# Loads split around the Laplacian, polynomial and matrix powers as units of the merges, rows and masks in a merge level

**Profile.** One profiled execution on the slowest core, in us unless ns is written; L12 is line 12 of the kernel. 1 busy time (PEld: TensorE's weight loads), 2 busy tenths in 40 slices (PEclk: granted clock), 3 DMA queues, 4 the chain that ended last, 5 costly groups with the idle time before them and its releaser, 6 DMA issues. The chain is left out here.

```text
span 4151.4 us, 77402 instructions
## 1 busy us (share of the span) xinstructions
PE 2843.8 (69%) x21043; PEld 2136.5 (51%) x21043; DVE 3157.0 (76%) x18105; ACT 864.7 (21%) x3720; POOL 1218.4 (29%) x5211
## 2 busy tenths in 40 slices
PE   4778778777776666665558667748496446769694
PEld 3666666666654545444448434425353225646662
DVE  4888888888888888888873788899999548942463
ACT  1212222222223333333320001001010002321201
POOL 1554555555555555555550111000000000000000
PEclk8555555555555555555555778879798668889868
DMA  1000000000000000000011000000000000000001
GB/s 59 2 2 2 2 2 2 2 2 2 2 2 2 1 2 1 1 1 1 1 55 32 1 1 1 1 1 0 0 1 0 0 0 0 0 0 0 0 1 41
DMA packets 23019, 23.83 MB, mean 6 GB/s; under 512 B 3024, under 2 KB 21328, under 8 KB 22096
## 3 DMA queue, kind: packets, MB, share of 16 engines
q1 hardware_dynamic: 22608, 19.17, 1.4%
HBM read 14.97 MB, written 4.19 MB: 5 GB/s over the span
## 5 line engine op out<-in xcount | busy, mean ns | idle before, releaser
L373 PE MATMUL h_sums<-h_P,ones 128*128 128x60 f32 (+3 forms) x1020 | 315.3, 404 | 244.3 <-DVE h_P L559 165.8
L831 PE MATMUL d_acc<-d_h,U 128*128 128x512 f32 x1024 | 471.4, 604 | 0.0
L381 PE MATMUL h_axp<-h_XV,ident 128*128 128x64 f32 x1018 | 337.2, 435 | 184.4 <-POOL h_XV L425 184.4
L354 PE MATMUL h_sums<-h_parts,ones 128*128 128x19 f32 (+2 forms) x1020 | 315.5, 399 | 188.0 <-DVE h_parts L512 163.0
L373 PEld LDWEIGHTS h_sums<-h_P,ones 128*128 128x128 f32 x1020 | 255.0, 310 | 304.9 <-issue 304.9
L362 PE MATMUL h_axp<-h_XV,x 128*128 128x4 bf16 x11514 | 388.5, 169 | 17.0 <-DVE h_CX L523 16.5
L354 PEld LDWEIGHTS h_sums<-h_parts,ones 128*128 128x128 f32 x1020 | 256.7, 312 | 273.9 <-DVE h_parts L512 234.1
L381 PEld LDWEIGHTS h_axp<-h_XV,ident 128*128 128x128 f32 x1018 | 254.4, 310 | 267.4 <-DVE h_y L597 218.3
L411 POOL TENSOR_TENSOR h_root<-urow,h_halves 128x1 f32<-128x1 f32 x510 | 278.1, 545 | 380.2 <-DVE urow L564 380.2
L362 PEld LDWEIGHTS h_axp<-h_XV,x 128*128 128x128 bf16 x11514 | 362.6, 105 | 33.9 <-DVE h_CX L523 25.4
L831 PEld LDWEIGHTS d_acc<-d_h,U 128*128 128x128 f32 x1024 | 188.8, 195 | 202.2 <-issue 202.2
(11 more groups left out here) (566 smaller groups left out, 6975.9 us busy)
## 6 DMA issues: line engine op xcount, KB each, us to landing
cut<-in_c_cut SPq DMA_DIRECT2D x1, 4608.0 KB, 14.0
x<-in_x SPq DMA_DIRECT2D x16, 256.0 KB, 4.3
out<-x SPq DMA_DIRECT2D x16, 256.0 KB, 3.6
adj<-in_adj SPq DMA_DIRECT2D x1, 1024.0 KB, 5.2
below<-in_c_below SPq DMA_DIRECT2D x1, 1024.0 KB, 7.3
neps<-in_c_neps SPq DMA_DIRECT2D x1, 1024.0 KB, 8.4
UT<-in_c_ramp SPq DMA_DIRECT2D x1, 1024.0 KB, 10.3
same<-in_c_same SPq DMA_DIRECT2D x1, 448.0 KB, 9.9
```

What stands on the lines that cost most here:

```text
L354: nc.tensor.matmul(PS1[:, lo:hi], m.ones[:], parts[:, lo:hi], start=True, stop=True).then_inc(sums_ready, 1)
L373: nc.tensor.matmul(PS2[:, :, T1 * c0:], m.ones[:], P2[:, :, c0:, :].rearrange("p i c t -> p i (c t)"), start=True, stop=True).then_inc(pv_ ...
L381: nc.tensor.matmul(sides(PSE), m.ident[:, r:r + 1].broadcast_to([P, P]), sides(XV[:, cr, 0:2 * RIGHT]), start=True, stop=True).then_inc(ro ...
L831: i = nc.tensor.matmul(acc, m.mixT[:, c, r * P:(r + 1) * P], src[:, :, c, :], start=False, stop=(c == C - 1), skip_group_check=True)
```

**Timings so far.**

| | us |
|---|---|
| median of three runs | 4145.84 (4143.9 to 4145.85) |
| profiled execution, its own time | 4153.18 |
| its span, first to last instruction | 4151.4 |
| busy in the span: PE, DVE, POOL, ACT | 2843.8, 3157.0, 1218.4, 864.7 |

**Computes.**

```
h = x @ fc_in_w.T + fc_in_b
w_eff = w * clip(d, 0, 1) @ w.T
repeat 8: h = h + (1/8) * (0.5 * sigmoid(alpha) * (adj @ h - h) + h @ w_eff - h + x)
x = layernorm(x + h)
```

**Change tried.** Four things are done.

1. Only `adj`, the identity, `L0_gnn_w` and `L0_gnn_d` are loaded by `load_everything`; SP issues the other loads in `build_laplacian` and waits for them at its end.
2. `build_laplacian` keeps only the forming of the step's feature matrix (now `mixF`). The polynomial's rounds, the transposes into `G` and `gT`, the eight matrix powers and their transposes become units at the head of `Diffusion`'s list, with costs and budgets of their own. ScalarE's copies move with them. The polynomial lies in the memory of `h`.
3. TensorE makes each of the two broadcast rows of a level with one matmul instead of four.
4. Masks, weights and penalties of a level are worked out once for a row of up to 512 elements (`live`, `z2`, and the penalty added to `drow` itself), instead of for each of four blocks. The diff shows this for the levels 256 and 512; the smaller ones do the same with one instruction for all blocks.

```diff
+        urgent = [(m.adj[:], chunked(dram["adj"])), (m.ident[:], dram["c_ident"])]
...
+            (urgent if name == "L0_gnn_w" else pairs).append((m.w[name][:], dram[name]))
...
+            (urgent if name == "L0_gnn_d" else pairs).append((m.w[name][:], dram[name].unsqueeze(1)))
...
-                load_everything(nc, pairs)
-                build_laplacian(nc, m)
+                load_everything(nc, urgent)
+                build_laplacian(nc, m, pairs)
...
+        @block.sync
+        def _(sp):
+            for dst, src in rest:
+                sp.dma_start(dst, src).then_inc(loaded, 16)
+            sp.wait_ge(loaded, 16 * len(rest))
...
-            grow(0)
-            grow(1)
             pe.wait_ge(diag_ready, 1)
...
-            for t in range(2, T_STEPS):
-                grow(t)
...
+            nc.scalar.activation(m.mixF[:], pp[:, 1, 0:P], ACT.Copy, scale=DT).then_inc(mix_taken, 1)
+            act.wait_ge(mix_taken, 2)
...
@@ read_tridiagonal: TensorE
-            pe.wait_ge(alpha_ready, 4)
-            for k in range(T_STEPS):
-                if k:
-                    pe.wait_ge(u_ready, k)
-                for r in range(C):
-                    for c in range(C):
-                        t = nc.tensor.matmul(ups[:, r:r + 1], m.mixT[:, c, r * P:(r + 1) * P], u[:, c, k:k + 1],
-                                             start=(c == 0), stop=(c == C - 1))
-                t.then_inc(ups_ready, 1)
...
@@ read_tridiagonal: GpSimd
+            pool.wait_ge(alpha_ready, 4)
...
@@ class Diffusion
-    COST = {T_STEPS + 1: 0.7, T_STEPS: 1.1}
-    BUDGET = (28, 34, 36, 42, 50, 66, 92, 140, 10000)
+    BUDGET = (32, 38, 39, 47, 59, 80, 118, 168, 10000)
...
+        for t in range(T_STEPS):
+            self.units += [(2.0, "poly", t, q, 0) for q in range((t + 1) // 3 + 1)] + [(8.5, "power", t, 0, 0)]
+        self.units += [(1.0, "coefficients", q, 0, 0) for q in range(3)] + [(1.0, "powers", 0, 0, 0)]
+        for g in range(B // GROUP):
+            self.units += [(0.7, "turn", g, 0, r) for r in range(C)]
+            self.units += [(1.1 if k == T_STEPS else 5.0, "step", g, k, r) for k in range(T_STEPS, -1, -1) for r in range(C)]
...
+            pe.wait_ge(self.taken, max(n - 1, 0) + 1)
...
+            elif kind == "power":
+                for row in range(C):
+                    for c in range(C):
+                        i = nc.tensor.matmul(bank[:, row:row + 1], m.mixT[:, c, row * P:(row + 1) * P], self.u[:, c, a:a + 1],
+                                             start=(c == 0), stop=(c == C - 1))
...
+            elif kind == "turn":
+                if a == 0 and r == 0:
+                    pe.wait_ge(m.x_loaded, 16 * B)
...
@@ merge_levels: TensorE
-                    for c in range(C):
-                        t = nc.tensor.matmul(rows[:, q, c * V:(c + 1) * V], m.ones[:] if size >= P else m.same[:, l, :],
-                                             diag[:, q, c * V:(c + 1) * V], start=True, stop=True)
+                    t = nc.tensor.matmul(rows[:, q, 0:C * V], m.ones[:] if size >= P else m.same[:, l, :], diag[:, q, 0:C * V],
+                                         start=True, stop=True)
...
@@ merge_levels: VectorE, levels 256 and 512
+                blocks_at = range(0, C * P, W)
...
-                    for c in range(C):
-                        t = v.tensor_reduce(k("mx", c), big[:, at[c]:at[c] + W], AX.X, ALU.max)
+                    for a in blocks_at:
+                        t = v.tensor_reduce(k("mx", a // P), big[:, a:a + W], AX.X, ALU.max)
...
+                    for a in blocks_at:
+                        t = v.tensor_scalar(live[:, a:a + W], zabs[:, a:a + W], R(a // P), k("mx", a // P), ALU.mult, ALU.is_gt)
+                    do(t)
+                    for a in blocks_at:
+                        v.scalar_tensor_tensor(z2[:, a:a + W], zsq[:, a:a + W], R(a // P), live[:, a:a + W], ALU.mult, ALU.mult)
+                do(v.tensor_scalar(BG, LV, -BIG, BIG, ALU.mult, ALU.add))
...
+                do(v.tensor_tensor(D, D, BG, ALU.add))
...
-                do(v.scalar_tensor_tensor(part(pen), part(work), 0.0, part(liveM), ALU.is_gt, ALU.mult))
...
-                do(v.tensor_scalar(part(pen), part(pen), -BIG, BIG, ALU.mult, ALU.add))
+                do(v.tensor_scalar(part(pen), part(work), 0.0, BIG, ALU.is_le, ALU.mult))
...
-                v.tensor_scalar(part(pen), part(liveM), -BIG, BIG, ALU.mult, ALU.add)
                 do(v.tensor_tensor(K("gap"), K("gap"), K("nl"), ALU.mult))
-                v.tensor_tensor(part(dist), part(dist), part(pen), ALU.add)
...
-                v.tensor_tensor(part(dist), part(dist), part(pen), ALU.add)
                 dve.wait_ge(root_out, roots)
...
+                v.tensor_tensor(Z, Z, LV, ALU.mult)
...
-                do(v.tensor_tensor(part(work), part(work), part(z2), ALU.mult))
+                    for c in range(C):
+                        t = v.tensor_tensor(work[:, c, 0:W], work[:, c, 0:W], zrow[:, at[c]:at[c] + W], ALU.mult)
+                    do(t)
```

More of the change, by code:

```diff
@@ L111, in _ @@
             t.then_inc(transposed, 1)
-            pe.wait_ge(poly_taken, 1)
+            pe.wait_ge(mix_taken, 1)
             pe.wait_ge(seeded, 2)
             nc.tensor.matmul(pp[:, 1, 0:P], wTd[:], wT[:], start=True, stop=False)
[L115 to L130, removed]
-            grow(0)
-            grow(1)
+            nc.tensor.matmul(pp[:, 1, 0:P], m.ident[:], keep[:], start=False, stop=True).then_inc(mix_ready, 1)
             pe.wait_ge(diag_ready, 1)
@@ L152, in _ @@
             nc.scalar.activation(wT[:], pp[:, 0, 0:P], ACT.Copy)
[L153 to L169, removed]
+            nc.scalar.activation(wTd[:], pp[:, 0, 0:P], ACT.Identity, scale=dcl[:]).then_inc(mix_taken, 1)
+            act.wait_ge(mix_ready, 1)
+            nc.scalar.activation(m.mixF[:], pp[:, 1, 0:P], ACT.Copy, scale=DT).then_inc(mix_taken, 1)
+            act.wait_ge(mix_taken, 2)
         @block.gpsimd
@@ L797, in __init__, with coefficients_of @@
         self.share, spent, level = [[] for _ in LEVELS], 0.0, 0
-        for n, (g, k, r) in enumerate(self.units):
-            cost = self.COST[k] if k in self.COST else 5.3
-            if spent + cost > self.BUDGET[level]:
+        for n, unit in enumerate(self.units):
+            if spent + unit[0] > self.BUDGET[level]:
                 level, spent = level + 1, 0.0
             self.share[level].append(n)
-            spent += cost
+            spent += unit[0]
+    def coefficients_of(self, t, q):
+        return 3 * q, min(t + 1, 3 * q + 2)
@@ L910, in _ @@
                     for j in range(w):
-                        t = nc.tensor.transpose(ps[:, c, j * P:(j + 1) * P], (work if size >= P else z2)[:, g + j, (c - g) * P:(c - g + 1) * P],
+                        t = nc.tensor.transpose(ps[:, c, j * P:(j + 1) * P], (work if size >= P else pen)[:, g + j, (c - g) * P:(c - g + 1) * P],
                                                 m.ident[:])
@@ new lines, in _ @@
+                do(v.tensor_scalar(BG, LV, -BIG, BIG, ALU.mult, ALU.add))
+                if flat:
+                    v.tensor_reduce(K("sumz"), cut(z2), AX.X, ALU.add)
+                else:
+                    for a in blocks_at:
+                        v.tensor_reduce(k("sumz", a // P), z2[:, a:a + W], AX.X, ALU.add)
+                do(v.tensor_tensor(D, D, BG, ALU.add))
+                if flat:
+                    do(v.tensor_tensor(part(dist), cut(drow), wide(m.d[:]), ALU.subtract))
+                    do(v.tensor_tensor(part(work), part(dist), every((order if fold else m.ramp[:, 0])[:, 0:W]), ALU.add))
@@ L993, in _ @@
[L993 to L1006 removed]
+                        t = v.tensor_scalar(dist[:, c, 0:W], drow[:, at[c]:at[c] + W], m.d[:, c:c + 1], None, ALU.subtract)
```

213 lines of the change are left out of this document (104 added, 109 removed).

**Estimate beforehand.** VectorE was taken to bound the merges, with idle waits at the load, polynomial, powers and rows; the reduction was unedited. 40.7 + 48.1 + 14.3 + 19.0 = 122.1 us off 4145.84 gave 4023.7, range 4009 to 4042 with the overrun.

**Outcome.** New time over old: 0.9705, so faster.

| | before | after |
|---|---|---|
| median of four runs each, us | 4145.78 (4143.9 to 4145.85) | 4026.55 (4024.99 to 4027.25) |
| ratio, 95% interval | | 0.9705 (0.9693 to 0.9717) |
| profiled execution, its span, us | 4153.18, 4151.4 | 4026.71, 4024.9 |

The kernel is 119.2 us faster; 122.1 were forecast, and 4026.55 lies 2.9 above the forecast time and inside the range. One thing has to be known to read the numbers: the stage that applies the reflectors, which the change does not touch, takes 114 us in some executions of one program and 118 to 120.5 in others, and the first profile of the kernel before had 120.4, so small differences are read here from stages of the profiles and not from medians.

What follows compares the result with a forecast made beforehand.

Steps and rivals of the forecast that it cites:

- Loads and polynomial: Ahead of the reduction: Laplacian runs beside the remaining loads, without the polynomial; loads end last; 40.7 us off.
- Powers: Reading of the tridiagonal matrix: the stage ends without waiting for the matrix powers; 48.1 us off.
- Rows: Merges: one matmul per row shortens VectorE's wait for the rows; 14.3 us off.
- Masks: Merges, VectorE: masks worked out on rows instead of blocks; 19.0 us off, mostly in levels 512 and 256.
- the forecast's row: Last merge level, VectorE: a waiting instruction starts 0.71 us after the one before, an independent one 0.61.
- Moved work: Merges: moved units cost nothing, covered by ScalarE's wait at the square root; 105 of 183 us used.
- the rival of overrunning shares: Levels 16 and 64: TensorE becomes the bound and gives back 6 to 18 us; 4030 to 4042; chance 0.14.
- The loads overlapped: Against the rival that transfers hold up the Laplacian: 17.9 instead of 40.7 us saved, 4046.5; chance 0.04.
- the 402 of that rival: Merges: TensorE's clock never rises in the steps, costing 402 us beyond cover; 4426; chance 0.03.

Runs made afterwards that it cites:

- e6: Changed kernel with the six large constants issued first among the 32 loads beside the Laplacian; 4024.36 us.
- the second profile: The kernel before, unchanged, profiled once more; 4145.18 us.
- e5: Changed kernel with the matrix powers formed again while the tridiagonal matrix is read, as before; 4073.57 us.
- e10: Changed kernel with an unneeded wait between each two of the four weighted sums of an update; 4052.92 us.
- e9: Changed kernel with the budget of level 64 raised from 80 to 98; 4034.81 us in a single execution.
- e4: Changed kernel with the masks of a level as four blocks again, rows still by one matmul; 4047.55 us.
- e7: Changed kernel with extra unused 512-column products on TensorE between a level's share and its transposes; 4020.88 us.
- e11: e7 with more extra products laid closer, also after the last products, and the large constants loaded first as in e6; 4011.66 us.
- e1: Kernel before with only the loads split, the polynomial left in the Laplacian's block; 4129.11 us.

**Why the prediction was right.**

**Loads and polynomial.** Right in mechanism and size: 29.70 for the Laplacian's end (29.7), `below` issued at 19.12 (19.3), the memset at 33.15 (33.4). That the loads would end last is shown by the wait of 3.45 and by e6, which takes it away. The first instruction at 6.94 (6.9) is in part luck. The forecast has `adj` land last, at 6.4; it landed at 5.84, since its 5.2 us already hold the 0.43 of its issue, and the last of the four to land was the small `L0_gnn_d`, at 6.48, 4.2 us after its issue: SyncE's queue waited for it. Some 1.8 us of the first profile's excess over its median lay in this stage, against what the forecast took: with the second profile the term is 39.2.

**Powers.** 47.1 to 47.4, within the bounds given (46 to 48.5), and e5 gives it back alone. VectorE's idle time at the stage's end fell by 49.05 - 1.00 = 48.05, as the sum had it; its own work there took 0.3 longer.

**Rows.** 14.7 to 15.0. In the first five levels the wait is 0.74 to 1.30 (1.1), in level 64 2.16 (1.85), in the widest 3.86, 3.15 and 3.76 (3.6): the count of instructions ruled below 128 columns and the columns above, as the sum had it.

**Masks.** 18.4 for 19.0. Level 512's stretch came out at 13.1 as added up. The price of a wait came out in e10 as 0.12, near the 0.10 of the forecast's row and not at nothing.

**Moved work.** VectorE waits for none of it. The tightest level had 76.5 of 81.2 us taken (77.8 of 80.9). The rest of the estimate was too high: over the first eight levels ScalarE's wait fell by 182.9 - 102.4 = 80.5 us, where the units were put at 105, and level 16, put at a margin like level 64's, had 10.2 us left. e9 shows that a fuller share would have been paid for nearly one for one, so the rival of overrunning shares was a matter of 4.7 us.

**What was mis-sized** is the "nothing" for the rest of the merges: the tails grew by 2.6 to 2.9 us, the largest part of the 3.5 to 5.0 by which the two sums fall short of 122.1. The forecast calls the wait for the rows "the one real wait of VectorE for TensorE"; in the same kernel VectorE also waits 18.9 us (19.1 in the second profile) for the products after the transposes, 14.1 of them in the last level, where the stretch of the earlier trace rows had already ended. So this wait had no term. That the medians differ by 119.2, nearer to 122.1 than either sum, is luck: the 0.6 to 2.1 us between them lie outside the edited stretches. The clock was up 8.3 us after the last level's first transpose, instead of 2.8 and 3.4 in the two profiles of the kernel before. e4 shows that the masks aren't the cause, e7 and e11 that the tails follow the clock and are shorter than in any other run where it was up throughout. Why the clock rose some 5 us later with the changed units stays open. The last tail is 20.7 to 20.9 us in the three profiles with the old units (e1 among them) and 22.7 to 23.4 in all nine with changed units and no wide extra products, whether the loads, the rows, the masks or the powers are put back. It isn't how long TensorE had been idle: in e5 the last level's share had ended 145 us before the square root, in e9 82, in the changed kernel 69, and the tail was 22.7 to 22.9 in all three.

**The rivals.** The loads overlapped, no share overran, and the steps had the full clock: their 512-column instructions took 596 ns in the mean, e7's extra ones at 1.00 took 592. The clock did show itself, at the tails, with 2.9 us against the 402 of that rival.

**What to carry to other kernels.**

Add up a change by the stretches of the chain that ends last, and give each moved piece the wait that covers it: here four separate edits summed to within 3 us of the measured gain, and one budget raised by 18 turned ten free units into 8 us. A product made wide instead of four narrow ones, and one reduction on a row instead of four on a block, pay where they lie on that chain; an added wait on VectorE cost about 0.12 us here. Where TensorE serves short stretches between long idle ones, look at its granted clock there: wide products without use, placed in its idle time, gave most of 14.9 us beyond the change; some 2.7 came from the order of the loads.

**What the runs showed of the hardware.**

**One-column products and the clock.** One-column f32 products kept TensorE busy for 57.90 of 58 us, and the granted clock went down to 0.50 under them and stayed there; 512-column ones held 1.00 for 71.5 us. The Trainium skill (TensorE: Matmul & The Clock Gate, Part 1: The HAM clock gate) has sustained activity release the clock; for one-column products these rows say otherwise, as the power products did before.

**The clock fell behind a gap of 2 us, and held over one of 3.3.** After 71 us at 1.00, an idle gap of 2.08 us was followed by a fall to 0.50 during the 16 transposes behind it (e7); with a gap of 1.16 ahead of the same transposes it stayed at 1.00 (e11). In e11 it stayed at 1.00 behind a gap of 3.30 in level 16 and fell behind one of the same length in level 32. The Trainium skill (TensorE: Matmul & The Clock Gate, HAM oscillation — how this bites in real kernels) says that idle gaps bring the throttle back; the runs agree that it fell behind gaps, and no run here tells what decides between two gaps of one length.

**The price of a wait on VectorE did not depend on the width.** 0.122 us per wait at 2 columns per block, 0.124 at 512.
